# Adding the gathered rows of every second pair on VectorE in PSUM, in place of an identity product on TensorE

**Profiler page.** One profiled execution on the slowest core, in us unless ns is written; L12 is line 12 of the kernel. 1 busy time (PEld: TensorE's weight loads), 2 busy tenths in 40 slices (PEclk: granted clock), 3 DMA queues, 4 the chain that ended last, 5 costly groups with the idle time before them and its releaser, 6 DMA issues. The chain is left out here.

```text
span 2189.4 us, 40531 instructions
## 1 busy us (share of the span) xinstructions
PE 1592.4 (73%) x8535; PEld 982.7 (45%) x8535; DVE 1526.1 (70%) x3654; ACT 547.4 (25%) x1506; POOL 1184.9 (54%) x1368
## 2 busy tenths in 40 slices
PE   1755623768787777785616689999999999999950
PEld 0655522423333333232404456666666666666520
DVE  4788889865555555555647545888888888888879
ACT  0433313300000000000604423333333333333323
POOL 3266500057777777777172532665666656666324
PEclk8555555776767677866857889999999999999965
DMA  5688800134444444443323321343433433343221
GB/s 123 191 257 246 241 17 0 42 87 111 110 107 110 109 111 109 110 111 82 87 51 102 82 73 50 97 105 95 108 95 103 104 96 103 99 105 96 64 68 54
DMA packets 266961, 225.11 MB, mean 103 GB/s; under 512 B 166033, under 2 KB 232652, under 8 KB 265948
## 3 DMA queue, kind: packets, MB, share of 16 engines
q0 software_dynamic: 45328, 123.85, 20.5%
q1 hardware_dynamic: 205691, 82.68, 15.4%
q10 hardware_dynamic: 15808, 17.04, 2.3%
HBM read 187.88 MB, written 35.49 MB: 102 GB/s over the span
## 5 line engine op out<-in xcount | busy, mean ns | idle before, releaser
L1759 POOL DMA_INDIRECT arena<-l_table,src_idx x440 | 484.6, 1101 | 338.1 <-PE banks L1871 116.8
L1304 PE MATMUL banks<-arena,onehot 128*128 128x272 f32 x880 | 438.7, 607 | 133.5 <-issue 43.6
L1207 POOL DMA_INDIRECT arena<-gcn_table,idx_ring x440 | 424.4, 965 | 128.8 <-issue 84.3
L1304 PEld LDWEIGHTS banks<-arena,onehot 128*128 128x128 f32 x880 | 183.8, 259 | 388.1 <-DVE onehot L1228 170.4
L1273 DVE TENSOR_TENSOR acc<-acc,banks 128x272 f32 x440 | 192.7, 438 | 223.2 <-PE banks L1304 219.4
L1930 PE MATMUL banks<-x,onehot 128*128 128x264 f32 x880 | 268.3, 425 | 28.2 <-ACT onehot L1977 17.7
L1871 PE MATMUL banks<-arena,ident 128*128 128x260 f32 x880 | 269.6, 388 | 0.0
L1983 ACT ACTIVATE x<-banks 128x512 f32<-128x512 f32 x233 | 138.9, 596 | 493.2 <-PE banks L1871 469.9
L2186 DVE TENSOR_TENSOR acc<-acc,banks 128x264 f32 x440 | 187.3, 426 | 71.7 <-DVE acc L2186 46.2
L1866 PE MATMUL banks<-xr_parts,place_ring 128*128 x1320 | 227.8, 280 | 5.3 <-ACT place_ring L1971 3.2
L469 ACT ACTIVATE small<-moments,eps_col 128x1 f32<-128x1 f32 x100 | 29.4, 295 | 666.4 <-DVE moments L447 666.4
(11 more groups left out here) (355 smaller groups left out, 2277.9 us busy)
## 6 DMA issues: line engine op xcount, KB each, us to landing
acc<-src_rows_d SPq DMA_DIRECT2D x110, 128.0 KB, 4.3
acc<-dst_rows_d SPq DMA_DIRECT2D x110, 128.0 KB, 5.2
place_ring<-attr_parts_d SPq DMA_DIRECT2D x440, 32.0 KB
attr_parts_d<-acc ACTq DMA_DIRECT2D x26, 384.0 KB, 5.8
arena<-gcn_table,idx_ring POOLq DMA_INDIRECT x440, 2.8
arena<-l_table,src_idx POOLq DMA_INDIRECT x440, 2.9
arena<-edge_attr_d SPq DMA_DIRECT2D x110, 32.0 KB
x<-terms_d SPq DMA_DIRECT2D x220, 5.0 KB
```

The source lines that it names most:

```text
L1207: pool.indirect_dma_start(g_ring[:, u, 0:cols], None, table, bass.IndirectOffsetOnAxis(ap=idx_ring[:, slot, u:u + 1], axis=0)).then_inc(g. ...
L1304: pe.matmul(bank[u % ACC_BANKS][:, 0:GCN_COLS], onehot[:, u, :], g_ring[:, u, :], start=True, stop=True).then_inc(g1.rows_used, 1)
L1759: pool.indirect_dma_start(slots[:, t % SLOTS, :], None, l3_table, bass.IndirectOffsetOnAxis(ap=src_idx[:, t:t + 1], axis=0)).then_inc(rows ...
```

**Starting point.**

- time, median of 3 runs: 2187.62 us (2185.62 to 2191.16)
- the profiled execution: its time, its span: 2191.48 us, 2189.4 us
- TensorE (PE) busy over the span: 1592.4 us (73%)
- VectorE (DVE) busy over the span: 1526.1 us (70%)
- GpSimd (POOL) busy over the span: 1184.9 us (54%)
- ScalarE (ACT) busy over the span: 547.4 us (25%)
- first and last identity product of the pass: 1247.7 and 2068.8 us

**Computes.**

```python
def _gatv2(x, edge_index, edge_attr, W_l, b_l, W_r, b_r, W_e, att, bias):
    x_l = (x @ W_l.T + b_l).reshape(n, HEADS, DIMS)
    x_r = (x @ W_r.T + b_r).reshape(n, HEADS, DIMS)
    ...
    e_feat = (e_attr @ W_e.T).reshape(-1, HEADS, DIMS)
    s = x_l[src] + x_r[dst] + e_feat
    s = jax.nn.leaky_relu(s, NEG_SLOPE)
    alpha = jnp.einsum('ehc,hc->eh', s, att)
    amax = jax.ops.segment_max(alpha, dst, num_segments=n)
    ex = jnp.exp(alpha - amax[dst])
    denom = jax.ops.segment_sum(ex, dst, num_segments=n)
    alpha = ex / (denom[dst] + 1e-16)
    out = jax.ops.segment_sum(alpha[..., None] * x_l[src], dst, num_segments=n)
    return out.reshape(n, FEAT) + bias
```

**Modification.** For odd pairs the matmul of the gathered rows with the identity is left out; the attribute product then ends the sum. VectorE gets a new step, fill(s): when TensorE has ended the sums of an odd pair and both items' rows have arrived, it adds the two slots' 520 columns to banks 2 and 3 in place. ScalarE's bend of an odd pair, and GpSimd's re-use of the semaphore slot, wait for that addition (filled3) where they waited for the sums. Even pairs stay as they were. In VectorE's order the new step stands in the odd steps, behind two additions of collected rows and ahead of the rest of the step.

```diff
--- before.py
+++ after.py
@@ -1699,6 +1699,7 @@
         placed3 = sem("placed3")
         summed3 = sem("summed3")
         bent3 = sem("bent3")
+        filled3 = sem("filled3")
         scaled3 = sem("scaled3")
         reduced3 = sem("reduced3")
         masked3 = sem("masked3")
@@ -1753,7 +1754,11 @@
             def _(pool):
                 for t in range(ITEMS):
                     if t >= SLOTS // 2:
-                        pool.wait_ge(summed3, (t - SLOTS // 2) // 2 + 1)
+                        s = (t - SLOTS // 2) // 2
+                        if s % 2 == 0:
+                            pool.wait_ge(summed3, s + 1)
+                        else:
+                            pool.wait_ge(filled3, s // 2 + 1)
                     if t >= SLOTS:
                         pool.wait_ge(weighed3, (t - SLOTS) // 4 + 1)
                     pool.indirect_dma_start(slots[:, t % SLOTS, :], None, l3_table,
@@ -1866,9 +1871,10 @@
                             pe.matmul(into, places, xr_parts[:, bass.ds(tiles[q][t % 4], 1), k, :].rearrange("p a f -> p (a f)"),
                                       start=(k == 0), stop=False)
                         pe.wait_ge(attrs3_in[t % 8], 16 * (t // 8 + 1))
-                        pe.matmul(into, attrs_turned[:, t // 4 % 2, t % 4, :], we_parts[:], start=False, stop=False)
-                        pe.wait_ge(rows3_in[t % (SLOTS // 2)], 16 * (t // (SLOTS // 2) + 1))
-                        ins = pe.matmul(into, ident[:], slots[:, t % SLOTS, :], start=False, stop=True)
+                        ins = pe.matmul(into, attrs_turned[:, t // 4 % 2, t % 4, :], we_parts[:], start=False, stop=s % 2 == 1)
+                        if s % 2 == 0:
+                            pe.wait_ge(rows3_in[t % (SLOTS // 2)], 16 * (t // (SLOTS // 2) + 1))
+                            ins = pe.matmul(into, ident[:], slots[:, t % SLOTS, :], start=False, stop=True)
                     ins.then_inc(summed3, 1)
 
                 def own_turn(o):
@@ -1984,7 +1990,10 @@
                     return act.copy(into[:, :, :, HEAD_DIM], sums[:, :, FEAT:L3_COLS])
 
                 def bend(s):
-                    act.wait_ge(summed3, s + 1)
+                    if s % 2 == 0:
+                        act.wait_ge(summed3, s + 1)
+                    else:
+                        act.wait_ge(filled3, s // 2 + 1)
                     if s >= 4:
                         act.wait_ge(reduced3, s // 2 - 1)
                     bend_pair(soft[:, s // 2 % 2, s % 2 * 2:s % 2 * 2 + 2, :], banks[:, s % 2 * 2:s % 2 * 2 + 2, :]).then_inc(bent3, 1)
@@ -2071,6 +2080,15 @@
                 def by_att(rows, n):
                     return dve.tensor_tensor(rows, rows, att_cols.unsqueeze(1).broadcast_to([P, n, L3_COLS]), ALU.mult)
 
+                def fill(s):
+
+                    dve.wait_ge(summed3, s + 1)
+                    for t in (2 * s, 2 * s + 1):
+                        dve.wait_ge(rows3_in[t % (SLOTS // 2)], 16 * (t // (SLOTS // 2) + 1))
+                    at = 2 * s % SLOTS
+                    sums = banks[:, 2:4, 0:L3_COLS]
+                    dve.tensor_tensor(sums, sums, slots[:, at:at + 2, :], ALU.add).then_inc(filled3, 1)
+
                 def scale_soft(q):
                     dve.wait_ge(bent3, 2 * q + 2)
                     by_att(soft[:, q % 2, :, :], 4).then_inc(scaled3, 1)
@@ -2196,6 +2214,8 @@
                     for q in quads_at(s, 20):
                         add(4 * q + 2)
                         add(4 * q + 3)
+                    if s % 2 == 1 and s < PAIR_STEPS:
+                        fill(s)
                     for q in quads_at(s, 2):
                         reduce_soft(q)
                     if 2 <= s < OWN_PAIRS + 2:
```

**After the run.** Run time went up by 1.8%.

The kernel became slower: 2227.91 us (2224.24 to 2234.88, 4 runs) for 2187.72; the ratio is 1.0177, with a 95% interval of [1.0159, 1.0196].

A forecast was written before the change was run, and what follows sets the result against it. TensorE was taken to bound the kernel before, VectorE after, at 6.98 us a quad for 7.04. From 2188, 6 and 8 us off gave 2174; 3 back for uneven quads made 2177 us, range 2155 to 2222.

The forecast's parts named there:

- TensorE sets the pace: Last layer's pass: TensorE busy 96.94 of 100 us, VectorE 81.97, so TensorE was taken to bound it.
- the 120 named: Gain in us over 100 quads from TensorE's saving alone, with 1.21 us less identity work per quad.
- The size of the addition: VectorE's new 128x520 sum, one per quad, estimated at 0.69 us from the measured slope over columns.
- VectorE's waits on TensorE should go as TensorE runs ahead.: Per quad, VectorE's waits of 0.34 us on TensorE's ends and 0.27 on the bend were to go.
- The old pace: Quad time before the change, taken as 500/71 = 7.04 us by counting quads in a window.
- 6.98 against 7.04: VectorE's forecast need per quad against the quad time before, in us; some 6 us gained over 100 quads.
- The gain of 8 us in the stretch in which VectorE has little to do: From 1300 to 1400, VectorE 62.52 busy: about seven quads keep 1.2 us each, 8 us.
- the sum: 2188 - 6 - 8 = 2174 us, with 3 given back for uneven quads: 2177.
- The four us of room on the hop from TensorE to VectorE to the bend: The new hop was to have 4 us of room, since that pair's banks are next wanted two pairs later.
- The strongest way to the other side: TensorE, idle a fifth of each quad, loses its clock: some 7.5 us a quad, 2230 us; slower was given 0.30.

The follow-up runs named there:

- the late start: The changed kernel, but pairs 1 and 3 keep the identity product and VectorE adds from pair 5 on; 2211.02 us, 1.0105.
- the products: Additions from pair 5 on, plus three extra float32 identity products on TensorE at each quad's start from the fourth on; 2201.47 us, 1.0035.

**Why the prediction was wrong.**

The forecast was 2177 us, a gain of 11; the kernel took 2228, 40 more. The main cause of the missing gain: VectorE's list of steps, with the addition in it, is longer than the pace the kernel had before. With TensorE kept at its full clock by extra products, VectorE needs 8.19 + 7.94 + 6.46 + 6.56 + 6.71 = 35.9 us for the five quads of a group, 1.0 of it in waits for TensorE; the kernel before took 9.37 + 7.11 + 5.53 + 6.57 + 6.71 = 35.3. So all that was taken off TensorE bought nothing, and three costs were left. Started later, so that the first pairs do not wait for VectorE, the change took 2211 us and no longer 1.0177 but 1.0105 of the time before: some 17 us. With TensorE also kept busy it took 2201.5 us, 1.0035 of the time before: 10 to 15 us are the clock's. The rest, 0.35% or 8 us ([1.0021, 1.005]), is VectorE's list: the time stayed 2200 when, beside that, ScalarE no longer waited for the addition. The traces divide the 40 us a little otherwise. The late start took 11.9 us off the stretch before the first weighing; the slow quads of 9.4 us, in which the clock fell, stood in 11 of 19 groups, in six with the late start and in none with the products, which makes the clock's part of these groups 700.7 - 683.3 = 17.4 us; and 683.3 - 674.6 = 8.7 us are the list's. Whether the late start itself makes the clock fall less often is not shown.

Step by step:

- "TensorE sets the pace", read from 97% busy against 82%. Half right. With half the identity products left out and nothing in their place, the pass gained 52 us and not the 120 named, because VectorE's list without the addition already takes 32.9 us a group of the 35.3. And VectorE's load alone, with nothing taken from TensorE, cost 60 us, some 20 of them the clock's. Both engines set the pace, in different quads of a group, and the mean shares hid it: scans and maxima made one quad 9.4 us long, 1.7 of it VectorE's wait for the ends that TensorE spreads for the scans (24.2 us in 14 waits), and a quad of 5.5 two places on made up for it.
- The size of the addition: forecast 0.69 us, measured 0.704. Right. In the list it is (35.9 - 32.9)/5 = 0.60 us on the mean, but not evenly: it adds 0.64 and 0.61 us to two quads, 0.82 and 0.93 to two in which it starts late, behind TensorE's sums (a wait of 0.23 us in one), and nothing to the one where VectorE waits for the spread ends anyway (1.06 us a group without the addition, 0.44 with it).
- "VectorE's waits on TensorE should go as TensorE runs ahead." This is the step that failed. VectorE needs 6.98 us a quad by the forecast's own terms; its waits for TensorE in the changed kernel are 27.1 us in 500, by 67.5 quads 0.40 us, and 6.98 + 0.40 = 7.38, where 500/67.5 = 7.41 was measured. Half of it stays with the clock kept (14.0 us in 500, by 500/7.18 = 69.6 quads, 0.20): the wait for the bend went, but the rows collected by TensorE, the ends it spreads for the scans and the sums of the odd pair must still be there at VectorE's next line. The old pace, too, was taken too low, 7.04 by counting quads in a window, where most whole groups give 35.3/5 = 7.06. So 6.98 against 7.04 was really 7.18 against 7.06, with the other sign.
- The gain of 8 us in the stretch in which VectorE has little to do: not there. From the first sums to the first weighing the kernel before takes 106.1 us, and even with the saving for nothing it is 103.9. From 1300 to 1400 the clock was 0.92 in that run and 0.98 before; whether that is what took the gain was not tested.
- The start was missing from the sum. VectorE waits 27.9 us for small tables at the head of its list; before, nothing of the first steps needed it. The first addition ended that: TensorE stood still for 20.6 us.
- The four us of room on the hop from TensorE to VectorE to the bend: misread. The placing, ScalarE's writing of the next quad's one-hot that TensorE needs, stands behind the bend in ScalarE's list, so the hop reached TensorE one pair later, not two, and TensorE waited there 61.0 us in 500. With the clock kept it cost no time by itself: with the full addition off the path the kernel took 2200 us, on it 2201. Putting the placing first (2231 us) gained nothing either, but the clock was lower in that run (0.94 for 0.97).
- The strongest way to the other side, the clock, was forecast at 2230 us with a grant near 0.71. It did come in part, 10 to 17 us of the 40, at a grant of 0.97 from 1500 to 2000. That the time came out near 2230 is a coincidence: the rest has other causes.

What stays open: halving the addition (one item of two) left a group at 36.0 us, where VectorE's list was counted at 34.5; VectorE's waits for TensorE grew by 1.3 us a group, as much as the shorter additions saved. That the chain from TensorE's sums through addition and bend to the placing then holds the quads too is supported by light quads (the two of a group without scans and maxima) that fell from 6.45 and 6.60 to 6.29 and 6.44 when it was opened, but in that run the clock fell to 0.96 and the time rose to 2215 us; the shorter list with the chain opened and the clock kept was not run. Additions in only two quads of a group, where the count gave 34.0 us, left it at 35.3, and why is open. And why the load alone cost some 40 us beside the clock's 20, more than the 10 to 23 expected of it, is argued only: the addition that waits for TensorE's sums (35.7 us in 500) stops VectorE from doing later work early and making up for the long quads.

**What to carry to other kernels.**

Before work is moved from a busy engine to a less busy one, count what each engine's list needs over the whole period that repeats (here a group of five quads), with its waits on itself and the exchanges within the period, not by the mean busy share: 82% busy was nearly full, since 0.60 us more a quad was too much. Such a count is a floor and not a forecast: it was met with the full addition (35.9 us) and with none (32.9), and missed where half of the work was moved (34.5 counted, 36.0 measured). Of the waits of the receiving engine, only those on the engine that is relieved, at a line that it can reach well ahead, may be written off. And look at what the receiving engine does at the head of its list, since its first steps may now have somebody waiting for them.

**What the runs showed of the hardware.**

TensorE's clock fell though none of its waits from 1500 to 2000 was longer than 1.2 us. In the changed kernel it waited for the placing once a quad (61.0 us in 68 waits), and one of four quads in a row was granted 0.80, with 7.79 us busy for some 6.0. The wait ahead of that quad was 1.02 us, and those ahead of the two quads before it, which kept 1.00, were 1.05 and 0.89; from 1714.5 to 1717.5 us the grant was 0.50 (full speed is 2.4 GHz, the lower level 1.2), and from 1718.5 on 1.00 again. Three small products a quad put into that wait of the late-start kernel brought the grant from 0.98 to 1.00 and 10 us: more work on TensorE, less time. Taking that wait away by putting the placing first did not keep the clock: it was 0.94, and TensorE waited elsewhere, for VectorE's additions of collected rows. The Trainium skill, page "TensorE: Matmul & The Clock Gate", section "A second HAM failure mode: psum-queue depth-cycling", says of a kernel that cycles through PSUM banks that frequent short idles between groups of matmuls make the clock go back and forth between its two levels; the traces here agree, with 0.50 and 1.00 inside one quad.

The addition in place in PSUM took 0.704 us for 128x520 float32, near the line through 128x256 (0.415) and 128x1024 (1.208) from SBUF: 0.415 + 264 x 0.793/768 = 0.69. PSUM as source and target cost next to nothing more.
